# Weight sums moved into the first stage, rounding pieces re-spaced, feed-forward rows prepared one tile earlier

## The diff under test

Twenty of the 64 pieces are summed by ScalarE in the first stage, from six staging slots in `big0` that the last three key groups fill later; the other 44 stay in steps 1 to 5, nine to a step. The eight rounding pieces of a step move: none in chunk 2, two in chunk 7. Row tiles 16 and 17 are prepared in step 14, and tile `i+3` in step `i` from there on; the loads of the feed-forward weights are issued in another order, and ScalarE runs a one-column exponential ahead of the score steps.

```diff
-ABS_STEP = (1, 1, 2, 2, 2, 2, 2, 1)
+ABS_SLOTS = ((), (0, 2, 4, 10, 13, 15), (0, 1, 6, 7, 8, 10), (0, 2, 4, 6, 13, 15), (0, 2), (), (), ())
+NA = sum(len(v) for v in ABS_SLOTS)
+ABS_STEP = (1, 1, 1, 1, 1, 1, 1, 2)
+QUANT_STEP = (1, 1, 0, 1, 1, 1, 1, 2)
...
+            def stage_w(u):
+                return big0[:, 20480 + (u % 6) * 2048:20480 + (u % 6 + 1) * 2048].bitcast(F32)
...
+                    def load_piece(u):
+                        if u >= 6:
+                            e.wait_ge(a_ab, u - 5)
+                        e.dma_start(out=stage_w(u), in_=wsrc(u)).then_inc(a_ws[u % 6], 16)
+
+                    for g in range(5):
+                        for s in range(banks(g)):
+                            u = abs_piece(g, s)
+                            if u is not None and u + 6 < NA:
+                                load_piece(u + 6)
...
+                        if g == 0:
+                            for u in range(6):
+                                load_piece(u)
...
+                            u = abs_piece(g, s)
+                            if u is not None:
+                                e.wait_ge(a_ws[u % 6], 16 * (u // 6 + 1))
+                                e.activation(out=stage_w(u), in_=stage_w(u), func=AF.Abs,
+                                             accum_out=wsum[:, u:u + 1]).then_inc(a_ab, 1)
...
-                k0 = 13 * (i - 1) + sum(ABS_STEP[:c])
+                k0 = NA + 9 * (i - 1) + sum(ABS_STEP[:c])
...
-            def quant_chunk(i, c):
-                return 8 * (i - 6) + c if 6 <= i <= 13 else None
+            def quant_chunks(i, c):
+                if not 6 <= i <= 13:
+                    return []
+                k0 = 8 * (i - 6) + sum(QUANT_STEP[:c])
+                return list(range(k0, k0 + QUANT_STEP[c]))
...
+                    for c in range(4):
+                        load_w1(c)
                     for f in range(16):
...
-                        if f == 0:
-                            for c in range(8):
+                        if f == 1:
+                            for c in range(4, 8):
                                 load_w1(c)
-                        if f == 1:
-                            for c in range(8):
+                        if f == 2:
+                            for c in range(1, 8):
                                 load_w2(c)
...
-                            if 16 <= i + 2 < 32:
+                            if i == 14:
                                 if c == 4:
-                                    row_scale(i + 2)
+                                    row_scale(16)
                                 if c == 5:
-                                    row_centre(i + 2)
+                                    row_centre(16)
+                                if c == 6:
+                                    row_scale(17)
+                                if c == 7:
+                                    row_centre(17)
+                            if i >= 15 and i + 3 < 32:
+                                if c == 4:
+                                    row_scale(i + 3)
+                                if c == 5:
+                                    row_centre(i + 3)
...
+                    e.activation(out=lp[1][:, 0:1], in_=stc(MV), func=AF.Exp, scale=0.0).then_inc(p_wrm, 1)
```

More of the change, by code:

```diff
@@ L109, in build_nc @@
         st = sb(es, "st", [128, 284], F32)
+        wsum = sb(es, "wsum", [128, 64], F32)
         pb = [es.enter_context(nc.psum_tensor(f"pb{i}", [128, 512], F32)) for i in range(8)]
@@ L172, in build_nc @@
             a_r2 = sem("a_ffn_norm_scale_made")
+            a_ws = [sem(f"a_w_piece_loaded{i}") for i in range(6)]
+            a_ab = sem("a_w_piece_summed")
             a_tin = [sem(f"a_tile_loaded{i}") for i in range(2)]
@@ L186, in norm_batch, with abs_piece @@
                 return 1 + sum(len(v) for v in NORM_SLOTS[:g]) + NORM_SLOTS[g].index(s) if s in NORM_SLOTS[g] else None
+            def abs_piece(g, s):
+                return sum(len(v) for v in ABS_SLOTS[:g]) + ABS_SLOTS[g].index(s) if s in ABS_SLOTS[g] else None
             def applied(t):
@@ L262, in _ @@
                         e.tensor_copy(wq[:, pi * 1024:(pi + 1) * 1024], stage_q(pi)).then_inc(a_wqc, 1)
[L263 to L267, removed]
+                    def load_piece(u):
[7 more added lines that the diff above has]
+                                load_piece(u + 6)
+                            if g < 4 and s >= 9 and s % 2 == 1:
+                                b = (s - 9) // 2
+                                e.wait_ge(a_ev, 16 * g + s + 1)
+                                e.dma_start(out=q_d[4 * g:4 * g + 4, :, b * 256:(b + 1) * 256].rearrange("t p f -> p t f"),
+                                            in_=qst_v[:, :, b * 256:(b + 1) * 256]).then_inc(a_qsp[b], 16)
+                        if g == 0:
+                            for u in range(6):
+                                load_piece(u)
                     for b in range(4):
@@ L330, in evict @@
                             e.wait_ge(a_wkc, 8)
+                        if g == 5 and s == 0:
+                            e.wait_ge(a_ab, NA)
                         if own and g and pi % 2 == 0:
@@ L467, in build_nc @@
             onesf = sb(es_b, "onesf", [128, 128], F32)
-            wsum = sb(es_b, "wsum", [128, 64], F32)
             mx8 = sb(es_b, "mx8", [128, 8], F32)
@@ L524, in build_nc @@
             p_fin = sem("p_last_half_done")
+            p_wrm = sem("p_table_warmed")
             p_mag = sem("p_magic_set")
@@ L608, in stage @@
                     def stage(u):
-                        src = d["wv_c"][u] if u < 8 else wsrc((u - 8) % 64)
+                        src = d["wv_c"][u] if u < 8 else wsrc(NA + u - 8) if u < 72 - NA else wsrc(u - 72 + NA)
                         e.dma_start(out=wst[u % 4], in_=src).then_inc(p_ws[u % 4], 16)
@@ L620, in _ @@
                         stage(u + 4)
-                    for k in range(64):
+                    for k in range(NA, 64):
                         if k % 2:
-                            e.wait_ge(p_abV, k // 2 + 1)
+                            e.wait_ge(p_abV, (k - NA) // 2 + 1)
                         else:
-                            e.wait_ge(p_abA, k // 2 + 1)
-                        stage(8 + k + 4)
+                            e.wait_ge(p_abA, (k - NA) // 2 + 1)
+                        stage(8 + k - NA + 4)
                     def load_row(f):
@@ L632, in _ @@
                         if k < 60:
-                            stage(72 + k + 4)
+                            stage(72 - NA + k + 4)
                         if k == 60:
@@ L668, in _ @@
                             load_row(f + 2)
+                        if f == 1:
+                            load_w2(0)
                 @blk.tensor
@@ L861, in abs_sum @@
                     def abs_sum(k):
-                        u = 8 + k
+                        u = 8 + k - NA
                         e.wait_ge(p_ws[u % 4], 16 * (u // 4 + 1))
@@ L866, in quantize @@
                     def quantize(k):
-                        u = 72 + k
+                        u = 72 - NA + k
                         e.wait_ge(p_ws[u % 4], 16 * (u // 4 + 1))
@@ L926, in _ @@
                                 if i == 6:
-                                    e.wait_ge(p_abA, 32)
-                                    e.wait_ge(p_abV, 32)
+                                    e.wait_ge(p_abA, 32 - NA // 2)
+                                    e.wait_ge(p_abV, 32 - NA // 2)
                                     e.reduce_sum(stc(TOT, 2), wsum[:].rearrange("p (a k) -> p a k", a=2),
@@ L962, in _ @@
                                     abs_sum(k)
-                            k = quant_chunk(i, c)
-                            if k is not None:
+                            for k in quant_chunks(i, c):
                                 quantize(k)
@@ L1004, in abs_sum @@
                     def abs_sum(k):
-                        u = 8 + k
+                        u = 8 + k - NA
                         e.wait_ge(p_ws[u % 4], 16 * (u // 4 + 1))
-                        if k:
-                            e.wait_ge(p_abA, k // 2)
+                        if k > NA:
+                            e.wait_ge(p_abA, (k - NA) // 2)
                         e.activation(out=wob, in_=wst[u % 4], func=AF.Abs,
@@ L1037, in _ @@
                                     out_evict(i - 1)
[L1038 to L1041, removed]
+                            if i == 14:
+                                row_norm(16)
+                                row_norm(17)
+                                row_round(16)
+                                row_round(17)
+                            if i == 15:
+                                row_norm(18)
                             for c in range(8):
@@ L1045, in _ @@
                                     if c == 4:
-                                        row_round(17)
```

(9 more changed lines are left out.)

## The program it belongs to

```python
xn = layernorm(x)                      # x: 4 x 4096 x 1024, float32
q, k, v = xn@Wq.T+bq, xn@Wk.T+bk, xn@Wv.T+bv
q = q*t + rotate_every_two(q)*t        # the same for k
attn = softmax(q @ k.T / sqrt(512)) @ v
def qlinear(x, w, b):
    sx = 127 / max|row of x|;  xq = clip(round(x*sx), -128, 127)
    sw = 1 / mean(|w|);        wq = clip(round(w*sw), -1, 1)
    return xq @ wq.T / (sx*sw) + b
h = gelu(qlinear(layernorm(xn), w1, b1))     # 1024 -> 4096
out = x + attn + qlinear(h, w2, b2)          # 4096 -> 1024
```

## Where the time went without the edit

| what | before |
|---|---|
| profiled execution, time / span of its slowest core (core 7) | 1205.33 / 1203.8 us |
| spans of the eight cores | 1180.1 to 1203.8 us |
| TensorE busy | 1143.7 us, 95% |
| VectorE busy | 705.9 us, 59% |
| ScalarE busy | 427.0 us, 35% |
| HBM read / written | 146.84 / 29.36 MB |
| landing of a 512 KB weight piece | 6.6 us median |

### Its profile

One profiled execution on the slowest core, in us unless ns is written; L12 is line 12 of the kernel. 1 busy time (PEld: TensorE's weight loads), 2 busy tenths in 40 slices (PEclk: granted clock), 3 DMA queues, 4 the chain that ended last, 5 costly groups with the idle time before them and its releaser, 6 DMA issues.

```text
span 1203.8 us, 18416 instructions; the slowest of 8 cores (1180.1 to 1203.8 us)
## 1 busy us (share of the span) xinstructions
PE 1143.7 (95%) x5506; PEld 525.2 (44%) x5506; DVE 705.9 (59%) x1398; ACT 427.0 (35%) x716; POOL 252.1 (21%) x323
## 2 busy tenths in 40 slices
PE   4899999899998989999999998999999999999998
PEld 2444444344443434444444443444444444444443
DVE  3576654335444467777788743666566655666653
ACT  2224351234432432222111134444444455444442
POOL 2310000412111122222232242211111112221100
PEclk9999999999999999999999998999999999999999
DMA  9955531969999999889888899744454444444333
GB/s 287 334 185 170 162 107 51 260 160 255 249 272 239 256 261 217 227 231 228 237 230 226 220 233 224 187 99 112 99 117 118 97 101 101 97 106 105 88 93 110
DMA packets 210018, 215.19 MB, mean 179 GB/s; under 512 B 163840, under 2 KB 163840, under 8 KB 209920
## 3 DMA queue, kind: packets, MB, share of 16 engines
q1 hardware_dynamic: 180288, 109.66, 39.7%
q0 software_dynamic: 29632, 104.35, 29.2%
HBM read 146.84 MB, written 29.36 MB: 146 GB/s over the span
## 4 chain that ended last, share of the span: by engine, by line
PE 63%; DMA 11%; DVE 5%; issue 3%; ACT 1%; DVEq 0%; SPq 0%; POOL 0%; ACTq 0%; POOLq 0%
PE pb L702 30%; PE pb L683 28%; DMA stg<-w_c 5%; PE pb L730 4%; DMA w1q_sp<-stg 3%; DMA pt<-pr 1%; DMA tin<-stg 1%; DVE fb L799 1%; DVE stg L874 1%; DVE stg L869 1%; ACT stg L1009 1%; DMA w2q_sp<-stg 1%; DVE obT L943 0%; DVE xr L899 0%; ACT pr L980 0%
## 5 line engine op out<-in xcount | busy, mean ns | idle before, releaser
L702 PE MATMUL pb<-big,pt 128*128 128x512 bf16 (+1 forms) x2048 | 470.8, 381 | 15.2 <-DMA pt<-pr 15.0
L683 PE MATMUL pb<-big,tin 128*128 128x512 bf16 (+1 forms) x2048 | 471.7, 382 | 4.3 <-DMA tin<-stg 3.1
L702 PEld LDWEIGHTS pb<-big,pt 128*128 128x128 bf16 x2048 | 200.7, 98 | 260.1 <-issue 21.1
L683 PEld LDWEIGHTS pb<-big,tin 128*128 128x128 bf16 x2048 | 201.0, 99 | 246.3 <-issue 12.3
L822 DVE SCALAR_TENSOR_TENSOR fb<-pb,st,big 128x512 f32<-128x512 f32 x128 | 95.7, 747 | 141.6 <-PE pb L683 102.0
L980 ACT ACTIVATE pr<-fb,st 128x512 bf16<-128x512 f32 x128 | 90.6, 711 | 235.9 <-DVE st L807 235.5
L1001 ACT ACTIVATE fb<-fb 128x512 f32<-128x512 f32 x128 | 80.2, 627 | 185.8 <-DVE fb L822 185.6
L799 DVE TENSOR_SCALAR_CACHE_REDUCE fb<-pb 128x512 f32<-128x512 f32 x128 | 87.7, 685 | 97.9 <-PE pb L683 87.5
L610 POOL DMA_DIRECT2D stg<-w_c x128 | 68.3, 533 | 313.0 <-DVE stg L874 146.9
L291 PE MATMUL pb<-xnT,wk 128*128 128x512 bf16 x512 | 115.0, 382 | 2.5 <-ACT xnT L428 2.5
L996 ACT ACTIVATE pr<-fb,st 128x512 f16<-128x512 f32 x128 | 94.7, 801 | 28.0 <-DVE st L844 28.0
(11 more groups left out here) (79 smaller groups left out, 686.1 us busy)
## 6 DMA issues: line engine op xcount, KB each, us to landing
stg<-w_c POOLq DMA_DIRECT2D x128, 512.0 KB, 6.6
x<-x_keys SPq DMA_DIRECT2D x32, 512.0 KB, 7.4
tab<-rope_c SPq DMA_DIRECT2D x32, 256.0 KB, 4.1
xr<-x_keys SPq DMA_DIRECT2D x16, 512.0 KB, 7.5
partial<-xr SPq DMA_DIRECT2D x16, 512.0 KB, 6.2
stg<-x_keys POOLq DMA_DIRECT2D x16, 512.0 KB, 4.6
xr<-partial SPq DMA_DIRECT2D x16, 512.0 KB, 3.7
out<-xr SPq DMA_DIRECT2D x15, 512.0 KB, 4.3
```

The lines of the kernel that those rows point to most:

```text
L683: mm = e.matmul(FB[k % 4][:], tin[t % 2][:, j * 128:(j + 1) * 128], (big0[:, c * 4096 + j * 512:c * 4096 + (j + 1) * 512] if t < 16 else w ...
L702: return e.matmul(bank[h][:], pt[:, c * 512 + s * 128:c * 512 + (s + 1) * 128], (big1[:, c * 4096 + s * 1024 + h * 512:c * 4096 + s * 1024 ...
```

## Timing with the edit

Faster: a run takes 1.2% less time than it did.

The kernel after the change takes 1192.84 us (median of six runs, 1192.35 to 1196.99) where the kernel before took 1206.48: a ratio of 0.9875, 95% interval 0.9836 to 0.9913.

What follows compares the result with a forecast made beforehand. TensorE was taken to set the time, busy 1143.7 of 1203.8 us, with idle time and lower-clock stretches to win. Terms 8 + 5 + 3 - 1 = 15 us off 1205.7 gave 1190 us, range 1180 to 1199.

Steps and rivals of the forecast that it cites:

- the sums that leave the score steps: Score steps, 300 to 420 us: 9 sums to a tile instead of 13, a third less weight traffic; about 8 us back.
- the rounding places: Chunk 2, 480 to 720 us: no rounding piece ahead of the attention output copy; about 5 of 13.9 us back.
- the earlier rows and the table load: First feed-forward row, 720 to 750 us: first four weight loads issued earlier, exponential's table loaded ahead; about 3 us.
- cost on the first stage: First stage: 20 sums of 1.06 us and their loads, with room in ScalarE and queues; 1 us lost.
- The way to the other side: Chunk 7: two rounding pieces hold VectorE some 3 us in 8 tiles, score banks late; 1215 us, 0.04 slower.

## Looking back

### Why the prediction came out right, and which of its terms did not

The forecast was 1190 us, 15 us off the time before; the measured time is 1192.84 us, 13.6 us under the median before, at a ratio of 0.9875 (15 us of 1206). Direction, size and range held. The sum behind it did not: it put 8 us on the sums that leave the score steps, 5 on the rounding places, 3 on the earlier rows and the table load, and 1 us of cost on the first stage. Net, only the 5 us were found. That the total was met is in part luck: the traces show 4.8 us on the mean core, and the rest lies in how the slowest core stands to the mean and in how executions of one kernel differ.

**The main cause is that one rounding piece of each tile left chunk 2, where it stood ahead of the output copy, for chunk 7, where VectorE idles.** With the new places alone the stretch from the total of the sums to the first fp8 second product fell from 339.6 to 333.2 us by mean of cores, and TensorE's wait for the copy from 11.1 to 4.2 us; with everything changed but the places they were 339.6 and 11.8 us, with all of it 333.9 and 3.0. The forecast's 5 us was a little small. With the places alone the kernel took 0.9933 of the time before (0.9892 to 0.9973), half the gain by the slowest core.

The mechanism is more than a piece less before the copy: between one tile's score maximum and the next tile's copy as many pieces stand as before, four. One of them moved ahead of a moment at which VectorE idles. The lines show VectorE before (core 5, step boundary at 585 us): the piece of chunk 7 ends, VectorE waits 3.61 us for the next tile's first score bank, then goes through three pieces to the copy.

```profile
585.05 0.69 DVE L879 TENSOR_SCALAR stg<-stg 128x1024 fp8e4<-128x1024 bf16 x1 [1.29 <-DMA w2q_sp<-stg]
589.35 0.69 DVE L799 TENSOR_SCALAR_CACHE_REDUCE fb<-pb 128x512 f32<-128x512 f32 x1 [3.61 <-PE pb L683]
...
598.92 0.69 DVE L879 TENSOR_SCALAR stg<-stg 128x1024 fp8e4<-128x1024 bf16 x1 [0.17 <-DMA w2q_sp<-stg]
...
600.14 0.68 DVE L943 COPY obT<-pb 128x1024 bf16<-128x1024 bf16 x1
```

TensorE of the same core had the transposes that the copy reads done at 596.5 us (595.84 + 0.61), and waited 1.07 us for the copy:

```profile
595.84 0.61 PE L722 MATMUL pb<-identb,ob 128*128 128x128 bf16 x8
...
600.97 1.89 PE L730 MATMUL pb<-wv,obT 128*128 128x512 bf16 x8 [1.07 <-DVE obT L943]
```

After the change (core 3) the second piece of chunk 7 fills VectorE's idle time, of which 1.99 us is left, and the copy starts 9.35 us after the first score bank (600.33 - 590.98) where it was 10.79 us before. TensorE takes it without a wait:

```profile
588.30 0.69 DVE L918 TENSOR_SCALAR stg<-stg 128x1024 fp8e4<-128x1024 bf16 x1 [0.76 <-DMA w2q_sp<-stg]
590.98 0.69 DVE L838 TENSOR_SCALAR_CACHE_REDUCE fb<-pb 128x512 f32<-128x512 f32 x1 [1.99 <-PE pb L722]
...
600.33 0.69 DVE L982 COPY obT<-pb 128x1024 bf16<-128x1024 bf16 x1
```

```profile
597.46 0.61 PE L761 MATMUL pb<-identb,ob 128*128 128x128 bf16 x8
...
601.36 1.89 PE L769 MATMUL pb<-wv,obT 128*128 128x512 bf16 x8
```

VectorE takes its work in the order of the program, though the copy's data were there 3.7 us earlier. The Trainium skill (PSUM — Partial Sum Buffer, Engine vs sequencer instructions) says the same, that the queues of ScalarE, VectorE and GpSimd are strict FIFO; these traces agree, with the 3.7 us above. The test of the place is the kernel with two pieces in chunk 7 whose gap is in chunk 3, just behind the copy: five pieces then stand ahead of the copy, TensorE waited for it by 19.6 us per core instead of 4.2, the stretch grew to 356.6 us and the kernel slowed to 1.0102 of before (1.0063 to 1.0142). A piece on the wrong side of the copy is worth 23 us over eight tiles (356.6 - 333.2), 2.9 us each.

**The moved sums were mis-sized: the cost of 1 us in the first stage is about 8.** The forecast read room from TensorE's 144.1 of 148 us and a DMA share of 0.44. Over the traced kernels that move the sums the first stage ends at 213.9 to 216.7 us, over those that don't at 206.7 to 207.7; the stretch of the sums takes 206.7 to 207.4 against 212.1 to 219.6. Loss and gain are both some 8 us, so that nothing is left of the forecast's 8 - 1. Between the two kernels that differ in the sums alone (the whole change, and the same with the sums back in the score steps) the loss is larger, 9.8 us (206.9 to 216.7), than the gain, 5.0 us (212.1 to 207.1). The rest of the gain may hold the exponential's table load of 1.28 us, which stood behind the first score maximum before (222.18 us on core 4) and ran ahead of it after; that part was not tried alone. With the sums back in the score steps the kernel took 1190.87 us, so they are not where the gain comes from. The loss comes from the loads: with ScalarE's sums cut to 64 columns the first stage still ended at 214.6 us. 10.5 MB more (20 pieces of 512 KB) pass through the same DMA engines, and what the stage was already loading lands later: the rope tables 6.4 us after their issue, the rows of `x` 10.9, in the traces of the slowest cores (4.1 and 7.4 before). TensorE's waits for ScalarE in the first stage, from 45 us on, grew from 2.0 to 8.7 us by mean of cores. They come by two ways. One is ScalarE, which waits for pieces that stand ahead of its norms. This is core 4 of the changed kernel, ScalarE and then TensorE:

```profile
69.20 1.06 ACT L482 ACTIVATE big<-big 128x1024 f32<-128x1024 f32 x1 [14.41 <-DMA big<-w_c]
...
74.70 1.06 ACT L482 ACTIVATE big<-big 128x1024 f32<-128x1024 f32 x1 [2.09 <-DMA big<-w_c]
...
75.75 4.62 ACT L447 ACTIVATE big<-x,st 128x1024 bf16<-128x1024 f32 x4
```

```profile
77.23 0.61 PE L331 MATMUL pb<-identb,big 128*128 128x128 bf16 x8 [4.55 <-ACT big L447]
```

The other is VectorE, which waits for the tables (20.3 us by mean of cores, 4.1 before) and so makes the statistics of the next rows later; ScalarE's norm waits for these, and TensorE for the transposed rows. The same core, VectorE, ScalarE, TensorE:

```profile
125.12 0.75 DVE L362 SCALAR_TENSOR_TENSOR big<-pb,bk,tab 128x512 bf16<-128x512 f32 x1 [3.63 <-DMA tab<-rope_c]
...
143.70 0.18 DVE L380 RECIPROCAL st<-st 128x4 f32<-128x4 f32 x1
```

```profile
143.97 0.20 ACT L439 ACTIVATE st<-st 128x4 f32<-128x4 f32 x1 [17.18 <-DVE st L380]
```

```profile
148.19 0.61 PE L331 MATMUL pb<-identb,big 128*128 128x128 bf16 x8 [3.06 <-ACT xnT L455]
```

What each way costs alone was not tried. The tables go out on SyncE's queue and the pieces on GpSimd's, and that does not keep them apart. The Trainium skill (DMA: Bandwidth & Descriptors, Issuing engines are not separate DMA queues) says that DMAs run on the same 16 engines and interleave whoever starts them; the later landings agree.

What the moved sums may do is even out the cores. The slowest core was 9.5 us above the mean of its execution's cores before (15 executions), and 8.8, 9.5 and 8.8 us in the three other kernels with all sums in the score steps; it was 6.7 us after, and 7.8, 6.1 and 7.7 us in the others that move them. Since the time is that of the slowest core, this would be 2 to 3 us. Together with the mean core (1193.1 to 1185.4 us over the same executions) it gives some 10 us of the 12.3 between the medians of these executions (1205.12 and 1192.84); those of the kernel before differ among themselves by more than the rest (1196 to 1211 us). Whether the evening out is caused by the moved sums was not tested further.

**The earlier rows and loads did not bring their share.** The forecast put 3 us on them and the table load, and expected the first feed-forward row's wait of 3.1 us to go. It went, and TensorE waits 6.3 us for the probabilities of tile 15 instead. In step 14 VectorE now scales both row 16 and row 17 ahead of that tile's score maximum, and both come late from GpSimd. Row 16 stands there behind the last rounding spill and behind the four weight loads that were moved ahead of it, which with their biases take GpSimd 4.4 us to issue (692.18 to 696.57); VectorE waits 9.13 us for it on core 4, where the kernel before had no wait. GpSimd, then VectorE:

```profile
692.18 0.53 POOL L680 DMA_DIRECT2D big<-w1q_sp  x1 [6.56 <-DMA w2q_sp<-stg]
...
696.57 2.35 POOL L694 TENSOR_TENSOR stg<-stg 128x1024 f32<-128x1024 f32 x1
```

```profile
701.52 1.22 DVE L813 TENSOR_REDUCE st<-stg 128x1 f32<-128x1024 f32 x1 [9.13 <-POOL stg L696]
```

Row 17 comes after that, since GpSimd first waits for ScalarE's rounding of row 16. The chain on core 4, from GpSimd to VectorE to ScalarE to TensorE, each fence from that engine's timeline:

```profile
705.27 0.59 POOL L663 DMA_DIRECT2D stg<-x_keys  x1 [3.86 <-ACT stg L1076]
...
708.39 2.34 POOL L696 TENSOR_TENSOR stg<-stg 128x1024 f32<-128x1024 f32 x1
```

```profile
710.91 1.22 DVE L813 TENSOR_REDUCE st<-stg 128x1 f32<-128x1024 f32 x1 [4.39 <-POOL stg L696]
...
714.13 0.15 DVE L846 TENSOR_SCALAR st<-st 128x1 f32<-128x1 f32 x1 [0.46 <-DVE st L844]
```

```profile
714.49 0.72 ACT L1027 ACTIVATE pr<-fb,st 128x512 bf16<-128x512 f32 x1 [0.40 <-DVE st L846]
```

```profile
728.02 3.57 PE L741 MATMUL pb<-big,pt 128*128 128x512 bf16 x8 [8.89 <-DMA pt<-pr]
```

VectorE's waiting, another 4.39 us, is passed to the exponentials. The first product after the wait takes 3.57 us where the same eight matmuls take 1.89 later in the trace: behind this wait TensorE ran at the lower of its two clocks, 1.2 GHz (the granted clock is 0.83 of 2.4 GHz from 720 to 750 us on this core). With rows and loads back in their former order the rounding stretch was 331.2 us, 2.7 less, and the kernel took 1193.11 us: no difference that can be told from noise, since the kernel whose first-stage sums were cut to 64 columns kept the earlier rows, waited 5.2 us for tile 15 and had 331.0 us in this stretch. The wait also takes the new rounding places: with the pieces back at one to a chunk and rows and loads still early it was 1.5 us. Why was not traced further.

**The way to the other side did not come.** It had two pieces in chunk 7 hold VectorE for 3 us a tile and delay the score banks. The second piece does wait for its spill (0.76 us in the line at 588.30 us above), and VectorE's waits for spills from 435 to 700 us grew from 10.6 to 20.6 us by mean of cores; but VectorE still idled 1.99 us for the bank behind it, and TensorE of the changed kernel waits for nothing but the copy in that window, on any core. The size that was feared, about 3 us a tile, did come with the same two pieces in chunk 7 when the piece of chunk 2 stayed as well, and then at the copy and not at the banks.

What stays open is how the gain divides. The parts do not add up: undoing the rounding places alone cost 5.7 us in their stretch but only 3 us of the time (1195.97 against 1192.84), and 1 us on the mean core over executions (1186.4 against 1185.4). In the series of runs that holds the kernel before at a mean core of 1191.8 us, the new places alone have 1183.3 and everything but the places 1186.4 (the whole change, in another series, 1185.4): each brings most of the gain without the other. The wait for tile 15 above is one place where the parts meet; others were not looked for. A gap in chunk 0 or 1, which would take a piece from ahead of the copy just as well, was not tried.

### What to carry to other kernels

Where an engine has to serve both a side task and a hand-over that TensorE waits for, look for the moment in its timeline at which it idles for TensorE, and put the side task just ahead of that moment rather than between it and the hand-over; count pieces from the idle moment to the hand-over, not per tile. Before moving loads to a stage with room, read what that stage loads already and who waits for it: a DMA share of 0.44 left room for the bytes, and the waits still came. Judge a change on eight cores by stretches averaged over all of them, since the slowest core before and the slowest after need not be the same one, and over several executions, since the same stretch differed by 4 us between kernels that share its code.

### What the runs showed that was not expected

- One place in the order of one engine moved the kernel from 0.9933 to 1.0102 of the time before, 1.7%, with the same instructions in both.
- The stretch of that slower kernel lost more than TensorE's wait for the copy: 356.6 - 339.6 = 17 us against 19.6 - 11.1 = 8.5 us more waiting. The granted clock was 0.97 from 435 to 700 us on core 0 of it, and 1.00 with the gap in chunk 2 there, so part of the rest may be the clock; that the idle gaps lowered it is not shown.
- ScalarE waited 14.41 us for the first weight piece of the first stage on core 4, where the DMA share from 60 to 208 us was 0.68, and VectorE's wait for small tables grew fivefold (4.1 to 20.3 us).
